# The end of a pipelined linear-attention kernel, written out for its last groups

**Profile.** How to read it: one execution, slowest core, us unless ns; L and a number is a source line. 1 busy time by engine, 2 the same in 40 slices (tenths; PEclk the granted TensorE clock), 3 DMA queues, 4 the chain that set the end, 5 groups by cost and what they waited for, 6 DMA issues and landing times.

```text
span 269.0 us, 13777 instructions
## 1 busy us (share of the span) xinstructions
PE 238.2 (89%) x5750; PEld 185.2 (69%) x5750; DVE 187.2 (70%) x841; ACT 165.2 (61%) x467; POOL 172.1 (64%) x326
## 2 busy tenths in 40 slices
PE   4777989999989999999999999998999999998300
PEld 1435667878768777878787878787787878877300
DVE  2656556777777797779777976785797788765630
ACT  2253545776757777677767766775776677666400
POOL 7033303329749777976797778778578877863784
PEclk9998899999999999999999999999999999999855
DMA  5901011012123122222321231223123121221112
GB/s 149 261 7 40 20 54 50 25 54 63 34 61 82 44 78 77 72 61 62 84 63 61 68 87 50 69 69 84 40 62 93 53 65 41 61 58 40 32 29 59
DMA packets 26306, 17.20 MB, mean 64 GB/s; under 512 B 3458, under 2 KB 25602, under 8 KB 26244
## 3 DMA queue, kind: packets, MB, share of 16 engines
q1 hardware_dynamic: 26244, 16.32, 21.7%
HBM read 6.47 MB, written 4.72 MB: 42 GB/s over the span
## 4 chain that ended last, share of the span: by engine, by line
PE 81%; POOL 4%; DVE 4%; ACT 3%; DMA 3%; SPq 2%; issue 2%; POOLq 0%; DVEq 0%
PE bankVS L347 14%; PE bankN L404 12%; PE bankX L480 8%; PE bankX L484 7%; PE bankVS L472 6%; PE bankN L388 6%; PE bankVS L452 6%; PE bankX L506 4%; PE bankST L423 4%; PE bankVS L440 3%; PE bankX L461 3%; PE bankVS L352 3%; DMA pix<-in_patches 3%; PE bankVS L449 1%; POOL y L859 1%
## 5 line engine op out<-in xcount | busy, mean ns | idle before, releaser
L584 ACT ACTIVATE A<-bankVS 128x512 f32<-128x512 f32 x72 | 43.0, 598 | 24.4 <-PE bankVS L352 24.4
L835 POOL TENSOR_TENSOR rr<-ms,minus_half 128x3 f32<-128x3 f32 x24 | 21.1, 880 | 51.9 <-DVE ms L750 51.9
L404 PEld LDWEIGHTS bankN<-vp,A 64*64 64x64 f32 x2304 | 45.4, 134 | 6.3 <-issue 2.1
L404 PE MATMUL bankN<-vp,A 64*64 64x17 f32 x2304 | 47.5, 205 | 1.9 <-issue 1.9
L347 PE MATMUL bankVS<-qbd,k 64*64 64x256 f32 x576 | 48.1, 400 | 0.2 <-ACT A L584 0.2
L838 POOL TENSOR_TENSOR rn<-ve,minus_half 128x3 f32<-128x3 f32 x24 | 20.5, 852 | 28.4 <-DVE ve L697 28.4
L859 POOL TENSOR_SCALAR y<-h,sc,rn 128x128 f32<-128x128 f32 x72 | 36.6, 519 | 2.4
L704 DVE TENSOR_TENSOR S<-bankST,cst 128x136 f32<-128x136 f32 x64 | 19.0, 297 | 21.7 <-PE bankST L423 21.4
L689 DVE BATCH_NORM_STATS2 stat<-h 128x6 f32<-128x128 f32 x144 | 32.2, 279 | 2.2 <-POOL h L848 2.2
L843 POOL TENSOR_SCALAR xn<-h,rn 128x128 f32<-128x128 f32 x72 | 31.9, 455 | 2.5
L848 POOL TENSOR_TENSOR h<-h,tt 128x384 f32<-128x384 f32 x24 | 24.2, 1009 | 4.0 <-DVE tt L775 4.0
(11 more groups left out here) (115 smaller groups left out, 519.6 us busy)
## 6 DMA issues: line engine op xcount, KB each, us to landing
result<-y SPq DMA_DIRECT2D x48, 96.0 KB, 2.4
qbd<-q SPq DMA_DIRECT2D x92, 48.0 KB, 1.9
h<-in_txt SPq DMA_DIRECT2D x32, 96.0 KB, 2.8
h<-in_txt SPq DMA_DIRECT2D x16, 64.0 KB
pix<-in_patches SPq DMA_DIRECT2D x1, 512.0 KB, 6.9
h<-himg SPq DMA_DIRECT2D x7, 64.0 KB
pix<-in_patches SPq DMA_DIRECT2D x1, 384.0 KB, 5.1
wts<-in_weights SPq DMA_DIRECT2D x1, 324.0 KB, 4.1
```

What stands on the lines that cost most here:

```text
L404: mm = pe.matmul(nd_ps[rows_of(half, hh), half, c0:c0 + W1E], A[j][tok, hh, h4, :], vp[r][tok, j, HB * hh + h4, :], start=False, stop=(h4 ...
L584: act.activation(A[j][:, :, :, :].rearrange("p b h l -> p b (h l)"), sc_ps, ACT.Relu).then_inc(s_A, 1)
```

**Old kernel.**

| what | value |
|---|---|
| time, median of 3 (lowest to highest) | 271.28 us (269.38 to 271.43) |
| the profiled execution: time / span | 270.84 us / 269.0 us |
| busy share of TensorE, VectorE, ScalarE, GpSimd | 89%, 70%, 61%, 64% |
| TensorE's last projection (group 23) ends | 252.80 us |
| GpSimd's output of group 20 | 249.63 to 250.95 us |
| last store issued behind | 265.55 us |
| two stores of 96 KB, issue to landing | median 2.3 us |

**Computes.**

```python
h = _L0_tok_ref(x, ...)                        # 64 image tokens for each batch
h = jnp.concatenate([h, txt], axis=1)          # (16, 576, 128)
h = h + _L0_attn_ref(_layernorm(h, axis=-1), ...)
h = h + _L0_ffn_ref(_layernorm(h, axis=-1), ...)

# the end of the attention
out = (num / den).reshape(Bsz, Lsz, D)
out = out @ out_w.T + out_b
rnorm = jax.lax.rsqrt(jnp.mean(out * out, axis=-1, keepdims=True) + EPS_NORM)
return out * rnorm * norm_scale
```

**Modification.** The loop ends with step 23, and what is left of groups 21, 22 and 23 is written out on each engine. TensorE turns group 22's output before the third tile's state of group 23 and not behind it. VectorE copies group 23's turned output `oT` (ScalarE before). Group 23's projection is not copied to `oc`: ScalarE's squares and VectorE's scaling read it in PSUM. The residual additions of groups 22 and 23 go from GpSimd to VectorE. On GpSimd the order is: powers of 21, root of 22, output of 21, root of 23, powers of 22 and one tile of its output, powers of 23 and one tile of its output. The three tiles of `y` of groups 22 and 23 are made by ScalarE, VectorE and GpSimd, one each; one half of each is stored by SyncE, the other by ScalarE, which issues both of its halves behind its last tile.

```diff
-        STEPS = range(-2, N_GROUPS + 4)
+        STEPS = range(-2, N_GROUPS)
+        NEXT_LAST, LAST = N_GROUPS - 2, N_GROUPS - 1
...
+            for g in (N_GROUPS - 4, N_GROUPS - 3):
+                store(g)
+            for g in (NEXT_LAST, LAST):
+                r = g % GROUPS
+                sp.wait_ge(s_ylast[g], TILES)
+                sp.dma_start(final[2 * (g // GROUPS)][:, TILES * r:TILES * r + TILES, :], y[r][0:C]).then_inc(s_out[r], 16)
...
+                if c == LAST:
+                    turn(m)
                 if new:
                     make_k(n)
                 if cur:
                     add_state(c, 2)
                     inter(c, 2)
-                if old:
+                if old and c < LAST:
                     turn(m)
...
+            turn(LAST)
+            project(LAST)
...
+            act.wait_ge(s_oc, NEXT_LAST + 1)
+            square(NEXT_LAST, oc[NEXT_LAST % GROUPS])
+            act.wait_ge(s_osq, NEXT_LAST + 1)
+            act.wait_ge(s_ops, LAST + 1)
+            square(LAST, o_ps)
+            for g in (NEXT_LAST, LAST):
+                r = g % GROUPS
+                act.wait_ge(s_rn2, 3 * g + 3)
+                act.wait_ge(s_out[r], 32 * (g // GROUPS))
+                act.activation(y[r][:, 0, :], h2[r][:, 0, :], ACT.Identity, scale=sc2[r][:, 0:1],
+                               bias=rn2[r][:, 1, 0:1]).then_inc(s_ylast[g], 1)
+            for g in (NEXT_LAST, LAST):
+                r = g % GROUPS
+                act.wait_ge(s_ylast[g], TILES)
+                act.dma_start(final[2 * (g // GROUPS) + 1][:, TILES * r:TILES * r + TILES, :],
+                              y[r][C:2 * C]).then_inc(s_out[r], 16)
...
+            out_statistics(LAST - 2)
+            r = LAST % GROUPS
+            dve.wait_ge(s_oTps, LAST + 1)
+            dve.tensor_copy(oT[r][:, :].rearrange("p (j b l) -> p b j l", j=TILES, b=2),
+                            oT_ps.rearrange("p b (j l) -> p b j l", j=TILES)).then_inc(s_oT, 1)
+            mean_square(NEXT_LAST)
+            scale_out(NEXT_LAST, oc[NEXT_LAST % GROUPS])
+            mean_square(LAST)
+            add_residual(NEXT_LAST)
+            scale_out(LAST, o_ps)
+            add_residual(LAST)
+            out_statistics(NEXT_LAST)
+            out_statistics(LAST)
+            for g in (NEXT_LAST, LAST):
+                r = g % GROUPS
+                dve.wait_ge(s_rn2, 3 * g + 3)
+                dve.wait_ge(s_out[r], 32 * (g // GROUPS))
+                dve.tensor_scalar(y[r][:, 1, :], h2[r][:, 1, :], sc2[r][:, 1:2], rn2[r][:, 1, 1:2], ALU.mult,
+                                  ALU.add).then_inc(s_ylast[g], 1)
...
+            def inverse_deviation(g):
+                r = g % GROUPS
+                pool.wait_ge(s_st2, 3 * g + 3)
+                pool.tensor_tensor(rn2[r][:, 0, :], ve2[r][:, 0, :], minus_half[:, :], ALU.pow).then_inc(s_rn2, 1)
+                pool.wait_ge(s_rn2, 3 * g + 1)
+                pool.tensor_tensor(rn2[r][:, 1, :], ve2[r][:, 1, :], rn2[r][:, 0, :], ALU.mult).then_inc(s_rn2, 1)
+                pool.tensor_scalar(sc2[r][:, :], rn2[r][:, 0, :], 1.0, None, ALU.add).then_inc(s_rn2, 1)
+                pool.wait_ge(s_rn2, 3 * g + 3)
+                if g >= GROUPS:
+                    pool.wait_ge(s_out[r], 32 * (g // GROUPS))
...
+            inverse_deviation(LAST - 2)
+            inverse_rms(NEXT_LAST)
+            normalise_out(LAST - 2, range(TILES)).then_inc(s_y, 1)
+            inverse_rms(LAST)
+            for g in (NEXT_LAST, LAST):
+                inverse_deviation(g)
+                normalise_out(g, (2,)).then_inc(s_ylast[g], 1)
```

More of the change, by code:

```diff
@@ L203, in build @@
         s_out = [sem(f"stored{g}") for g in range(GROUPS)]
+        s_ylast = {g: sem(f"y_ready{g}") for g in (N_GROUPS - 2, N_GROUPS - 1)}
         text = txt.rearrange("b (c l) d -> b l c d", l=C)
@@ L279, in _ @@
                                      q[n % GROUPS][h4::HB, x0:]).then_inc(s_qbd[n % GROUPS], 16)
-                if 0 <= c - 4 < N_GROUPS:
+                if 0 <= c - 4:
                     store(c - 4)
+            for g in (N_GROUPS - 4, N_GROUPS - 3):
[4 more added lines that the diff above has]
+                sp.dma_start(final[2 * (g // GROUPS)][:, TILES * r:TILES * r + TILES, :], y[r][0:C]).then_inc(s_out[r], 16)
             for r in range(GROUPS):
@@ L584, in relu_scores, with square @@
                 act.activation(A[j][:, :, :, :].rearrange("p b h l -> p b (h l)"), sc_ps, ACT.Relu).then_inc(s_A, 1)
+            def square(g, src):
+                for j in range(TILES):
+                    ins = act.activation(sq[j][:, :], src[:, j, :], ACT.Square, accum_out=ss[g % GROUPS][:, j:j + 1])
+                ins.then_inc(s_osq, 1)
             for c in STEPS:
@@ L589, in _ @@
                 r, mr, ar, er_ = n % GROUPS, m % GROUPS, a % GROUPS, e % GROUPS
-                if 0 <= e < N_GROUPS:
+                if 0 <= e:
                     act.wait_ge(s_oc, e + 1)
-                    for j in range(TILES):
-                        ins = act.activation(sq[j][:, :], oc[er_][:, j, :], ACT.Square, accum_out=ss[er_][:, j:j + 1])
-                    ins.then_inc(s_osq, 1)
+                    square(e, oc[er_])
                 if new:
@@ L734, in ahead_statistics, with mean_square, scale_out, add_residual @@
                 statistics(stat[a % GROUPS], mv[a % GROUPS], ve[a % GROUPS], s_stat, a, h[a % H_RING], LN_EPS)
+            def mean_square(g):
+                r = g % GROUPS
+                dve.wait_ge(s_osq, g + 1)
+                dve.tensor_scalar(ms[r][:, :], ss[r][:, :], 1.0 / D, RMS_EPS, ALU.mult, ALU.add).then_inc(s_ms, 1)
+            def scale_out(g, src):
+                r = g % GROUPS
+                dve.wait_ge(s_rr, g + 1)
+                for j in range(TILES):
+                    ins = dve.scalar_tensor_tensor(tt[r][:, j, :], src[:, j, :], rr[r][:, j:j + 1], scale[:, :],
+                                                   ALU.mult, ALU.mult)
+                ins.then_inc(s_t, 1)
+            def add_residual(g):
+                r = g % GROUPS
+                dve.wait_ge(s_t, g + 1)
+                dve.tensor_tensor(h2[r][:, :, :], h[g % H_RING][:, :, :], tt[r][:, :, :], ALU.add).then_inc(s_h2, 1)
+            def out_statistics(g):
+                r = g % GROUPS
+                dve.wait_ge(s_h2, g + 1)
+                statistics(stat2[r], mv2[r], ve2[r], s_st2, g, h2[r], LN_EPS)
             for c in STEPS:
@@ L738, in _ @@
                 new, cur, ahead = 0 <= n < N_GROUPS, 0 <= c < N_GROUPS, a < N_GROUPS
-                scaled, done = 0 <= e < N_GROUPS, 0 <= f < N_GROUPS
+                scaled, done = 0 <= e, 0 <= f
                 r, er_, fr = n % GROUPS, e % GROUPS, f % GROUPS
                 if done:
-                    dve.wait_ge(s_h2, f + 1)
-                    statistics(stat2[fr], mv2[fr], ve2[fr], s_st2, f, h2[fr], LN_EPS)
+                    out_statistics(f)
                 if cur:
@@ L748, in _ @@
                 if scaled:
-                    dve.wait_ge(s_osq, e + 1)
-                    dve.tensor_scalar(ms[er_][:, :], ss[er_][:, :], 1.0 / D, RMS_EPS, ALU.mult, ALU.add).then_inc(s_ms, 1)
+                    mean_square(e)
                 if new:
@@ L772, in _ @@
                 if scaled:
[L773 to L777, removed]
+                    scale_out(e, oc[er_])
                 if cur:
@@ L827, in _, with inverse_rms, normalise_out @@
             pool.wait_ge(s_const, 1)
+            def inverse_rms(g):
+                r = g % GROUPS
+                pool.wait_ge(s_ms, g + 1)
+                pool.tensor_tensor(rr[r][:, :], ms[r][:, :], minus_half[:, :], ALU.pow).then_inc(s_rr, 1)
+            def inverse_deviation(g):
+                r = g % GROUPS
+                pool.wait_ge(s_st2, 3 * g + 3)
[6 more added lines that the diff above has]
+                    pool.wait_ge(s_out[r], 32 * (g // GROUPS))
+            def normalise_out(g, tiles):
+                r = g % GROUPS
+                for j in tiles:
+                    ins = pool.tensor_scalar(y[r][:, j, :], h2[r][:, j, :], sc2[r][:, j:j + 1], rn2[r][:, 1, j:j + 1],
+                                             ALU.mult, ALU.add)
+                return ins
             for c in STEPS:
                 a, e, f = c + 2, c - 2, c - 3
[L831 to L836, removed]
+                ar = a % GROUPS
+                if 0 <= e:
+                    inverse_rms(e)
+                if a < N_GROUPS:
                     pool.wait_ge(s_stat, 3 * a + 3)
@@ L845, in _ @@
                     ins.then_inc(s_ln, 1)
-                if scaled:
+                if 0 <= e:
                     pool.wait_ge(s_t, e + 1)
[L848 to L861, removed]
+                    pool.tensor_tensor(h2[e % GROUPS][:, :, :], h[e % H_RING][:, :, :], tt[e % GROUPS][:, :, :],
+                                       ALU.add).then_inc(s_h2, 1)
+                if 0 <= f:
```

(4 more changed lines are left out.)

**Effect.** Change in run time: -1.3%.

The changed kernel takes 266.61 us, median of 6 runs (265.21 to 267.49), beside 271.23 us (269.38 to 272.29) for the kernel before. The ratio is 0.9868, with a 95% interval of 0.9833 to 0.9902, which on 271.23 us is 3.6 us (2.7 to 4.5). The two profiled spans are 264.2 us and 269.0 us.

The account below looks back on a forecast made before the run. TensorE was taken to bound most of the kernel, and GpSimd's queue the end behind the last projection. 271.28 - 3.2 (earlier last output) + 0.3 (stores) gave about 268.3 us, range 266.3 to 269.9.

Parts of the forecast that it names:

- reasons for a slower kernel: Rearranged VectorE and ScalarE queues hold up the last projection; ScalarE's first store and function-table change cost; over 3 us, 272.0 us; chance 0.03.
- The last output, predicted 3.2 us earlier: At the kernel's end, GpSimd's last tile was to finish at about 262.3 us, against 265.55 us before.
- The walk along GpSimd's queue: From 250.95 us, GpSimd's operations and VectorE's statistics for groups 21 to 23 timed in the new order, to about 262.3 us.
- GpSimd goes straight from group 20's output to the powers of 21.: At the end, the powers of group 21 start at 250.95 us and take 1.45 us, to 252.4 us.
- The output of group 21 takes 1.32 us.: GpSimd's normalisation of group 21, between the roots of 22 and 23, lasts 1.32 us, to 254.65 us.
- The other steps of the walk: Root of 23 to 255.55 us, VectorE's scaling 256.5, addition 257.1, statistics 258.4 and 259.8, GpSimd's last tile about 262.3.
- The additions on VectorE: Residual addition on 384 columns at the end: 0.56 us on VectorE where GpSimd takes 0.99 us.
- The stores: Last stores: two queues issue in parallel, but 288 KB instead of 192 KB land at the end; 0.3 us added to the time.
- The removed copy brings nothing: Dropping group 23's projection copy (0.49 us) gains nothing, since its root waits for GpSimd's queue until 254.65 us.

**Why the prediction was right, and which of its steps were not.**

The prediction said 268.3 us, 3.0 us less than before, all of it at the end (its own terms add up to 268.4 us; the 0.3 us that it "takes off" are taken off the gain). Measured are 266.61 us and, by the paired ratio, 3.6 us less (2.7 to 4.5). The direction and the place were right. Of its steps two were mis-sized and two had the wrong sign, and none of its reasons for a slower kernel appeared. Times of the end are counted from the start of ScalarE's copy of group 21's projection, which lies ahead of all that the change touches; a "root" is GpSimd's power -1/2 of a group's mean square, and "powers" are its three small operations on a group's statistics.

**The main cause of the gain is that GpSimd, whose queue sets the end, has 3.5 us less to do there: two of the three output tiles of each of the last two groups (1.6 us) and their residual additions (1.9 us).** It waits for VectorE 0.4 us more than before (3.12 us and 2.69 us), and its output of group 21 takes 0.6 us more. From the end of group 20's output to the last output that leaves 2.5 us (12.08 us and 14.60 us).

The runs in which one part was undone show what each is worth:

- With all three tiles on GpSimd again the end was 1.59 us longer (21.74 against 20.15 us). The tiles count in full.
- With the additions on GpSimd again and GpSimd's order that of the loop (root of 22, addition of 22, powers and output of 21, root and addition of 23) the end was 1.46 us longer (21.61 us). So the additions and the order together are worth 1.46 us, and they are two cures for one ill, the wait for VectorE between a root and its addition. With the additions alone back on GpSimd, behind both roots, the end was 19.38 us: there the order is worth 2.23 us (GpSimd waits 3.2 us for VectorE in the loop's order and 0.7 us in the new one), and the move of the additions to VectorE costs 0.77 us. What the order is worth with the additions on VectorE was not run; an estimate from the rows is 0.1 to 0.7 us.
- With both halves stored by SyncE the span ended 3.40 us behind the last output, with the second queue 3.18 us behind it.
- Ahead of VectorE's normalised output of group 23 the changed kernel loses 0.4 us (6.55 us in place of 6.17 us), and 0.9 us in its second profile.

1.59 + 1.46 - 0.38 is 2.7 us; measured in one piece it is 22.66 - 20.15 = 2.51 us, and 22.66 - 20.66 = 2.0 us by the second profile of the changed kernel. Group 23's turned output, copied by VectorE and not by ScalarE, was not undone by itself; behind that copy VectorE's mean square of group 22 ends 0.8 us before GpSimd gets to the root that needs it (249.89 and 250.72 us).

**The last output, predicted 3.2 us earlier, came 2.5 us earlier.** The walk along GpSimd's queue had the right order of events, with these steps off:

- *GpSimd goes straight from group 20's output to the powers of 21.* It waited 0.34 us for group 21's statistics, since VectorE's normalised output of group 23 comes 6.55 us and not 6.17 us behind the copy of group 21's projection. Undoing the new place of TensorE's turn gave under 0.1 us of that back. What was overlooked is TensorE ahead of it, where 0.41 us of idle time with no releaser stands in front of group 23's last products.
- *The output of group 21 takes 1.32 us.* It took 1.92 us, the largest single miss (0.6 us). VectorE now scales group 22 (two inputs in SBUF) and adds its residual (the same) at that moment. Without the addition it took 1.55 us, and with nothing of VectorE beside it 1.30 us. The Trainium skill, SBUF — State Buffer, "Who interferes with whom", says that a VectorE instruction with two SBUF inputs contends with a GpSimd instruction that reads SBUF; the three lengths agree with it.
- The other steps of the walk were 0.2 us shorter together, mostly VectorE's scaling and addition of group 23 (1.38 us to the start of the statistics, where 1.55 us were put). The statistics of 22 take the 1.3 us that were put; those of 23 end 0.8 us before GpSimd gets to them (258.26 and 259.04 us).

**The additions on VectorE were taken for a gain, as 0.56 us for 0.99 us.** That compared lengths, and not places. Once both roots stand ahead, GpSimd has 2.78 us of idle time in front of the statistics, so its additions would be free; VectorE has none between its scaling of group 23 and the statistics, and its addition of group 23 stands in front of group 22's statistics. In the new order this step had the wrong sign.

**The stores were booked as 0.3 us lost**, for 288 KB in place of 192 KB at the end; 0.27 us were gained (3.18 us behind the last output in place of 3.45 us). ScalarE issued group 22's half at 260.44 us, while its last tile was still being made and 0.6 us before the last two halves, and these two were issued side by side; on one queue they are 0.6 us apart.

**That the end as a whole comes out as forecast is in part luck.** The terms forecast 2.9 us to the end of the span, and the first pair of profiles shows 2.8 us, because 0.7 us too much at the last output and 0.6 us too little in the stores cancel.

**The removed copy brings nothing**: right. The squares of group 23 end at 251.86 us, and the root that needs them starts at 253.49 us, behind GpSimd's own output of group 21.

**The rest of the difference is not at the end.** By the first pair of profiles the end explains 2.5 us to the last output and 0.27 us behind it, 2.8 us, and by the second profile of the changed kernel 2.3 us. The interval of the paired 3.6 us (2.7 to 4.5) holds the first and not the second. The two profiles that were compared differ by 2.0 us more, ahead of the end: 1.5 us at half clock near 25 to 29 us and 0.5 us of an idle time of TensorE with no releaser but its own issue. The kernel before, profiled once more, had the full clock at that place and was still slower at the start (first projection copied at 49.73 us and not at 48.03 us), so the half clock isn't a property of that kernel's text alone. Eight profiles show that copy between 46.5 and 49.7 us. That the changed kernel also starts a little faster on average is neither shown nor excluded: the six timings of kernels with a written-out end all lie 0.1 to 0.7% below what their ends explain, and no trace says where that comes from.

**What to carry to other kernels.**

When a pipelined loop drains, write its last steps out and walk the one engine whose queue the end follows. Work taken off that engine counts in full where it has no wait behind it (1.6 us for four tiles). Where it hands a result over and waits for the answer, put its other work into the wait: with the additions on GpSimd, doing group 21's output between group 22's root and its addition, and both additions behind both roots, was worth 2.2 us. Moving the additions away cures the same wait, so the two gains don't add up. Before moving an operation to an engine that does it faster, see which of the two engines is idle in that stretch: the additions, 0.56 us on VectorE and 0.99 us on GpSimd, still made the end 0.77 us longer on VectorE in the new order. And measure an end from a point in the trace just ahead of the change, since two executions of the same kernel differed by 1.7 us before their first copy of a projection.

**What the hardware showed that was not expected.**

- Three GpSimd tile operations took 1.30 us with VectorE idle, 1.55 us beside VectorE's scaling from two SBUF inputs, and 1.92 us beside that scaling and an addition from two SBUF inputs. Beside VectorE's statistics, which have one input, they took 1.32 us (at 249.63 us in the kernel before).
- TensorE was granted 1.2 GHz for about 3.5 us near 25 to 29 us in one execution and 2.4 GHz in another, with the same work and the same times up to 24.9 us; it had been busy 0.2 us and 0.14 us in the two microseconds before. It cost 1.5 us.
- VectorE's mean square on 128x3 elements, 0.15 to 0.26 us long elsewhere at the end, took 0.97 us where it began 0.04 us behind a GpSimd addition of 0.99 us, and ended with it (at 254.85 us, in the kernel with the additions on GpSimd in the loop's order).
- In front of group 23's last products TensorE or its weight load idles 0.21 to 0.93 us, with no releaser but its own issue, in all six profiles of the written-out end, and begins them in the two profiles of the kernel before with no such gap. There a gap of 0.66 us of the same kind stands 0.5 us earlier, in front of the weights for the products with the state. Undoing the turn brought that gap back and left 0.21 us of the later one, and the products came under 0.1 us earlier. Why is open.
